# The router's transposes and products computed in the cross attention instead of the experts

### Which function is being tuned?

```python
y1 = _ln(x + _mha(x, in_proj_w, in_proj_b, out_proj_w, out_proj_b), ln1_g, ln1_b)
...
gates = jax.nn.softmax(xf @ wg, axis=-1)       # xf: 4096 tokens x 128, wg: 128 x 8
idx = jnp.argmax(gates, axis=-1)
mask1 = jax.nn.one_hot(idx, E, dtype=x.dtype)
loc = jnp.sum((jnp.cumsum(mask1, 0) - 1.0) * mask1, -1).astype(jnp.int32)
keep = loc < cap
```

### Which lines change?

The router's weights `wg` are loaded with the weights of the cross attention. For each round v, once its four tiles are normalized, the cross attention turns them into the PSUM tile psO (`turn_normed`), ScalarE scales and keeps them (`evacuate_normed`; the own tile in `own_T`, the other three in a slot of xT), TensorE multiplies them by `wg` into psO (`route`), and ScalarE copies the logits to SBUF (`keep_logits`). Five of the eight rounds are handled in the loop, three rounds behind (LATE = 3), one ahead of the gathering, and two among the heads of the gathering. The experts begin with the maximum, reading the logits from SBUF. Three tiles of the cross attention's bias rows now lie in the memory of `meet`.

```diff
+    LATE = 3
...
+    brest = meet[:, 0, 0:4].rearrange("p t c -> p (t c)").bitcast(F32)
+    bhigh, bmid = (meet[:, 1, 2 * k:2 * k + 2].rearrange("p t c -> p (t c)") for k in range(2))
...
             def turn_o(j):
...
+                if j >= LATE - 1:
+                    pe.wait_ge(s["logits_sb"], min(j - LATE + 2, TB - LATE))
...
+            def turn_normed(v):
+
+                pe.wait_ge(s["normed"], v + 1)
+                pe.wait_ge(s["oT"], v + 2 if v + LATE < TB else TB)
+                if v:
+                    pe.wait_ge(s["logits_sb"], v)
+                for l in range(L):
+                    mm = pe.transpose(psO[:, l * P:(l + 1) * P], places_of(Y, v)[:, l], ident[:])
+                mm.then_inc(s["vT_ps"], 1)
+
+            def route(v):
+
+                pe.wait_ge(s["vT"], 2 * (v + 1))
+                for l in range(L):
+                    mm = pe.matmul(psO[:, l * E:(l + 1) * E], own_T[:, v] if l == 0 else xT[:, (v + LATE + 2) % XTS, l],
+                                   wg[:], start=True, stop=True, skip_group_check=True)
+                mm.then_inc(s["logits"], 1)
...
                 count(4 * j)
                 if j + 1 < TB:
                     project(j + 1, range(0, 2))
+                if j >= LATE:
+                    turn_normed(j - LATE)
                 count(4 * j + 1)
                 if j + 1 < TB:
                     project(j + 1, range(2, L))
+                if j >= LATE:
+                    route(j - LATE)
                 count(4 * j + 2)
...
             turn_o(TB - 1)
+            turn_normed(TB - 3)
+            route(TB - 3)
             gather(0)
             output(TB - 1)
             for h in range(1, H):
                 gather(h)
+                if h == 2:
+                    turn_normed(TB - 2)
+                if h == 3:
+                    route(TB - 2)
+                if h == 9:
+                    turn_normed(TB - 1)
+                if h == 10:
+                    route(TB - 1)
...
         @block.scalar
...
+                if j >= LATE + 2:
+                    act.wait_ge(s["logits"], j - LATE - 1)
                 act.activation(xT[:, j % XTS].rearrange("p l c -> p (l c)"), psX[:], ACT.Copy).then_inc(s["xT"], 1)
...
+            def evacuate_normed(v):
+                act.wait_ge(s["vT_ps"], v + 1)
+                act.activation(own_T[:, v], psO[:, 0:P], ACT.Identity, bias=scale1[:, 1:2], scale=scale1[:, 0:1])\
+                    .then_inc(s["vT"], 1)
+                act.wait_ge(s["y_ps"], min(v + 2, TB))
+                act.activation(xT[:, (v + LATE + 2) % XTS, 1:L].rearrange("p l c -> p (l c)"), psO[:, P:L * P], ACT.Identity,
+                               bias=scale1[:, 1:2], scale=scale1[:, 0:1]).then_inc(s["vT"], 1)
+
+            def keep_logits(v):
+                act.wait_ge(s["logits"], v + 1)
+                act.activation(places_of(logits, v), psO[:, 0:L * E].rearrange("p (l e) -> p l e", l=L), ACT.Copy)\
+                    .then_inc(s["logits_sb"], 1)
...
             for j in range(TB):
+                if j >= LATE:
+                    evacuate_normed(j - LATE)
                 exponentials(j)
+                if j >= LATE:
+                    keep_logits(j - LATE)
                 if j + 1 < TB:
                     evacuate_qkv(j + 1)
...
-def experts(nc, V, YS, ident, scale1, scale2, router):
+def experts(nc, V, YS, ident, own, logits, scale2, router):
...
-            turn(0)
-            for g in range(groups):
-                if g + 1 < groups:
-                    turn(g + 1)
-                pe.wait_ge(s["yT"], g + 1)
-                for k in range(GR):
-                    t = g * GR + k
-                    mm = pe.matmul(psG[:, t * E:(t + 1) * E], tile(g, k), wg[:], start=True, stop=True,
-                                   skip_group_check=True)
-                mm.then_inc(s["logits"], 1)
...
         @block.gpsimd
...
-            pool.wait_ge(s["yT_ps"], TB // GR)
             pool.tensor_tensor(V[:, 0:TB], V[:, 0:TB], row(0), ALU.mult).then_inc(s["own"], 1)
...
         @block.vector
...
-            dve.wait_ge(s["logits"], groups)
-
-            dve.tensor_reduce(mx[:], G, AX.X, ALU.max).then_inc(s["router"], 1)
+            dve.tensor_reduce(mx[:], logits[:], AX.X, ALU.max).then_inc(s["router"], 1)
             dve.wait_ge(s["router"], 1)
-            dve.tensor_tensor(lg[:], G, per(mx[:]), ALU.subtract).then_inc(s["router"], 1)
+            dve.tensor_tensor(lg[:], logits[:], per(mx[:]), ALU.subtract).then_inc(s["router"], 1)
```

More of the change, by code:

```diff
@@ L103, in __init__ @@
         self.win, self.wout, self.biases = tile("m_win", [P, 3 * D]), tile("m_wout", [P, D]), tile("m_biases", [P, 4 * D])
-        self.upto = tile("m_upto", [P, P], BF16)
+        self.upto, self.wg = tile("m_upto", [P, P], BF16), tile("m_wg", [P, E])
         self.w = w
@@ L110, in loads @@
                 (self.biases[:, 3 * D:4 * D], w["m_bout"].broadcast_to([P, D])),
-                (self.win[:], w["m_win"]), (self.wout[:], w["m_wout"]), (self.upto[:], w["upto"])]
+                (self.win[:], w["m_win"]), (self.wout[:], w["m_wout"]), (self.upto[:], w["upto"]),
+                (self.wg[:], w["e_wg"])]
 def load_and_normalize(nc, w, V, X, XN, ident, side, scale1, scale2, bias, joined, joined_b, later):
@@ L317, in __init__ @@
     def __init__(self, tile, w, joined, joined_b):
-        self.wg, self.earlier, self.first = tile("e_wg", [P, E]), tile("e_earlier", [P, NT]), tile("e_first", [P, E])
+        self.earlier, self.first = tile("e_earlier", [P, NT]), tile("e_first", [P, E])
         self.upper, self.ones = tile("e_upper", [P, P]), tile("e_ones", [P, P])
@@ L324, in loads @@
         w = self.w
-        return [(dst[:], w[name]) for dst, name in ((self.wg, "e_wg"), (self.earlier, "earlier"), (self.first, "first"),
+        return [(dst[:], w[name]) for dst, name in ((self.earlier, "earlier"), (self.first, "first"),
                                                     (self.upper, "upper"), (self.ones, "ones"))] + \
@@ L1723, with cross_attention @@
 CAP = B * N // E
-def cross_attention(nc, XN, Y, ident, w, weights, sc, qk_parts, qst, kst, kparts, vparts, ksel, vsel, later):
+def cross_attention(nc, XN, Y, ident, w, weights, sc, qk_parts, qst, kst, kparts, vparts, ksel, vsel, scale1, own_T, logits,
+                    later):
     BITS = 32
     XTS = 4
+    LATE = 3
     with ExitStack() as ctx:
         m = Memory(nc, ctx, "m_")
-        win, wout, biases, upto = weights.win, weights.wout, weights.biases, weights.upto
-        brest = m.sb("brest", [P, 4 * D])
-        bhigh, bmid = m.sb("bhigh", [P, 4 * D], BF16), m.sb("bmid", [P, 4 * D], BF16)
+        win, wout, biases, upto, wg = weights.win, weights.wout, weights.biases, weights.upto, weights.wg
         brows, ones = m.sb("brows", [P, 4 * D], BF16), m.sb("ones", [P, P], BF16)
@@ L1760, in cross_attention @@
             pn pv half_o o oT_ps oT y_ps y stats mv var rstd shift normed limit met counted rejected above need ranked
-            tied taken placed places chosen zeros meet key key_sb val val_sb later""".split()}
+            tied taken placed places chosen zeros meet key key_sb val val_sb vT_ps vT logits logits_sb later""".split()}
         block = ctx.enter_context(nc.Block())
@@ L1933, in keep_keys @@
                 act.activation(ksel[own(h), h // 2], psKey[h % 2][own(h), :], ACT.Copy).then_inc(s["key_sb"], 1)
-            act.activation(bhigh[:], biases[:], ACT.Copy).then_inc(s["bhigh"], 1)
+            act.activation(bhigh, biases[:], ACT.Copy).then_inc(s["bhigh"], 1)
             evacuate_x(0)
@@ L1939, in _ @@
             act.wait_ge(s["brest"], 1)
-            act.activation(bmid[:], brest[:], ACT.Copy).then_inc(s["bmid"], 1)
+            act.activation(bmid, brest, ACT.Copy).then_inc(s["bmid"], 1)
             act.activation(brows[32:33], brest[32:33], ACT.Copy).then_inc(s["brows"], 1)
@@ L1956, in _ @@
             evacuate_o(TB - 1)
+            evacuate_normed(TB - 3)
+            keep_logits(TB - 3)
             keep_keys(0)
@@ L1961, in _ @@
                 keep_keys(h)
+                if h == 2:
+                    evacuate_normed(TB - 2)
+                if h == 3:
+                    keep_logits(TB - 2)
                 if h == 7:
                     normalize(TB - 1)
+                if h == 9:
+                    evacuate_normed(TB - 1)
+                if h == 10:
+                    keep_logits(TB - 1)
         @block.gpsimd
@@ L1971, in _ @@
             pool.wait_ge(s["bhigh"], 1)
-            pool.tensor_tensor(brest[:], biases[:], bhigh[:], ALU.subtract).then_inc(s["brest"], 1)
+            pool.tensor_tensor(brest, biases[:], bhigh, ALU.subtract).then_inc(s["brest"], 1)
             pool.wait_ge(s["bmid"], 1)
@@ L2172, in _ @@
             dve.tensor_tensor(X[:], X[:], Y[:, 0:TB], ALU.add)
-def experts(nc, V, YS, ident, scale1, scale2, router):
+def experts(nc, V, YS, ident, own, logits, scale2, router):
     GR = 4
```

(34 more changed lines are left out.)

### What does the profiler show before the change?

How to read it: one execution, slowest core, us unless ns; L and a number is a source line. 1 busy time by engine, 2 the same in 40 slices (tenths; PEclk the granted TensorE clock), 3 DMA queues, 4 the chain that set the end, 5 groups by cost and what they waited for, 6 DMA issues and landing times. The chain is left out here.

```text
span 1297.8 us, 43214 instructions; the slowest of 8 cores (1290.5 to 1297.8 us)
## 1 busy us (share of the span) xinstructions
PE 1084.7 (84%) x16917; PEld 772.4 (60%) x16917; DVE 954.3 (74%) x2480; ACT 768.1 (59%) x1833; POOL 549.1 (42%) x907
## 2 busy tenths in 40 slices
PE   2837767789997823799995899999999999999985
PEld 1625656456655611466662567777777777777764
DVE  5169988767760485799973888888888988888851
ACT  1122422366664102699981687887888877887862
POOL 2123441011111011000002887887878878887840
PEclk9878869689987666799996999999999999999995
DMA  8355000000000003624303112122122122111100
GB/s 237 64 82 81 2 1 4 22 4 4 5 4 2 1 0 100 177 85 137 106 2 124 38 32 84 32 64 86 31 66 84 35 63 84 51 51 30 32 23 11
DMA packets 51398, 69.54 MB, mean 54 GB/s; under 512 B 12848, under 2 KB 43066, under 8 KB 50252
## 3 DMA queue, kind: packets, MB, share of 16 engines
q1 hardware_dynamic: 50884, 66.55, 18.8%
q10 hardware_dynamic: 312, 0.22, 0.1%
HBM read 46.58 MB, written 4.13 MB: 39 GB/s over the span
## 5 line engine op out<-in xcount | busy, mean ns | idle before, releaser
L894 POOL TENSOR_TENSOR w_turned<-w_tc,w_tsn 128x512 f32<-128x512 f32 x120 | 152.7, 1273 | 8.4 <-DVE w_tsn L769 8.2
L1407 ACT ACTIVATE a_prT<-a_psE 128x512 f32<-128x512 f32 (+1 forms) x192 | 100.9, 579 | 67.8 <-PE a_psE L1250 63.5
L518 PE MATMUL w_psQK<-w_wqkv,w_xsT 128*128 128x512 f32 x240 | 128.7, 619 | 10.0 <-DVE w_tsn L769 9.3
L691 ACT ACTIVATE w_pr<-w_psS,w_nmax 128x64 f32<-128x64 f32 x480 | 111.3, 315 | 42.2 <-DVE w_nmax L784 41.6
L922 POOL TENSOR_TENSOR w_qk<-w_turned,w_rn 128x512 f32<-128x512 f32 x120 | 128.0, 1066 | 8.0
L1696 DVE CUSTOM_DVE_ANT_0 c_z<-c_ps,c_bt 128x1024 f32<-128x1024 f32 x80 | 97.5, 1220 | 17.7 <-PE c_ps L1598 14.6
L1670 ACT ACTIVATE c_pr<-c_z,c_nmax 128x1024 f32<-128x1024 f32 x80 | 92.2, 1153 | 21.9 <-DVE c_nmax L1696 16.5
L766 DVE TENSOR_TENSOR w_tc<-w_psQK,w_rot 128x512 f32<-128x512 f32 x120 | 81.7, 681 | 15.2 <-ACT w_sq L659 14.7
L659 ACT ACTIVATE w_sq<-w_psQK 128x512 f32<-128x512 f32 x120 | 72.1, 601 | 35.0 <-PE w_psQK L518 33.5
L1610 PE MATMUL c_ps<-ident,c_pr 128*128 128x128 f32 x640 | 89.1, 283 | 0.3 <-ACT c_prT L1662 0.3
L769 DVE TENSOR_TENSOR w_tsn<-w_psQK,w_rot 128x256 f32<-128x256 f32 x240 | 89.2, 413 | 0.0
(11 more groups left out here) (349 smaller groups left out, 2878.6 us busy)
## 6 DMA issues: line engine op xcount, KB each, us to landing
c_bt<-bias SPq DMA_DIRECT2D x16, 768.0 KB, 6.5
w_vs<-w_v SPq DMA_DIRECT2D x120, 96.0 KB, 2.1
w_wqkv<-Wqkv_dram SPq DMA_DIRECT2D x5, 1536.0 KB, 7.0
w_wo<-Wo_dram SPq DMA_DIRECT2D x6, 512.0 KB, 3.9
w_vs<-w_v SPq DMA_DIRECT2D x96, 32.0 KB, 1.9
V<-x_dram SPq DMA_DIRECT2D x4, 512.0 KB, 6.1
ln_w1T<-e_w1T_dram SPq DMA_DIRECT2D x1, 2048.0 KB
ln_w<-e_w_dram SPq DMA_DIRECT2D x1, 2048.0 KB
```

Of the source, the lines that this page charges most:

```text
L518: pe.matmul(psQK[:], xsT[:, WIN + t * P:WIN + (t + 1) * P], wqkv[:, b, u, 0:2 * GW], start=True, stop=True)\
L691: e = act.activation(pr[:, n % PR, c, keys], psS[:, c, keys], ACT.Exp, bias=nmax[:, n % 2, c, f:f + 1])
L894: pool.tensor_tensor(turned[:, n % 3], tc[:, n % 2].rearrange(flat), tsn[:, n % 2].rearrange(flat), ALU.add)\
L1407: act.activation(prT[:, j % 2, u, 0:width], psE[n % BANKS][:, 0:width], ACT.Exp).then_inc(s["probs"], 1)
```

### How long did it take before?

| | before |
|---|---|
| time, median of 3 runs | 1361.89 us (1301.56 to 1383.99) |
| the profiled execution, time | 1299.6 us |
| the profiled execution, span of the slowest core | 1297.8 us |
| TensorE busy | 1084.7 us (84%) |
| VectorE busy | 954.3 us (74%) |
| ScalarE busy | 768.1 us (59%) |
| GpSimd busy | 549.1 us (42%) |
| granted TensorE clock, mean of the cores | 0.902 to 0.907 |

### What was expected?

TensorE was taken to bound the experts' start and VectorE the cross attention's loop. The terms -20.5 + 1 + 2.5 + 2.5 = -14.5 us, from the profiled 1299.6 us, led to a forecast of 1286 us, range 1275 to 1352 us.

### Faster or slower?

The kernel now needs 1.4% less time.

| | before | after |
|---|---|---|
| time, median of 4 runs | 1331.72 us (1299.25 to 1383.99) | 1281.53 us (1281.21 to 1293.34) |
| the profiled execution | 1299.6 us | 1281.21 us |
| TensorE busy | 1084.7 us | 1070.2 us |
| VectorE busy | 954.3 us | 957.9 us |
| granted TensorE clock, mean of the cores | 0.902 to 0.907 | 0.913 to 0.919 |

The ratio of the comparison is 0.9858, with a 95% interval of 0.9834 to 0.9882: about 18.5 us of 1300 less, a gain clear of noise and under 2%. Some runs have one die at a lower clock and take longer (up to 1383.99 us before, 1293.34 us after), so the two medians stand further apart (50 us) than the kernels do; the ratio leaves such runs out.

A forecast was written before the change was run, and what follows sets the result against it.

The forecast's parts named there:

- a sum of -14.5 us: Whole kernel: -20.5 + 1 + 2.5 + 2.5 us, 1.1% of the profiled 1299.6 us.
- the sum had 5: Cost of the moved work in the cross attention: +2.5 us in the loop and +2.5 us behind it.
- The range up to 1352 us: Whole kernel: 1275 to 1352 us, upper end set by earlier repeated runs spreading from 1301.56 to 1383.99 us.
- The wait in the experts, -20.5 us: Start of the experts: the router's maximum no longer waits 21.2 us for TensorE's products and starts at once, -20.5 us.
- One us for a colder TensorE at the answers: Experts: without the router work in front, TensorE may run the first answers longer at low clock, +1 us.
- The loop of the cross attention, +2.5 us: Cross attention loop, bound by VectorE: the added router work delays five rounds by 0.5 us each, +2.5 us.
- the count behind the router's products comes late by some tenths: Cross attention loop: the count following the added products is late, five rounds at 0.5 us, +2.5 us.
- the 1.3 us taken for a round of 8.3 us: Cross attention loop: a round takes about 8.3 us and leaves TensorE about 1.3 us, spent waiting for VectorE's comparison.
- The added work just about fills TensorE: Cross attention loop: about 1.4 us of added work at full clock against about 1.3 us TensorE has left per round.
- Behind the loop, +2.5 us: After the cross attention loop: two of three remaining steps, 1.4 to 2 us each, partly covered, +2.5 us.
- The strongest way to the other side, 1309 us,: Cross attention: TensorE limits the loop at low clock, 30 us added against 20.5 saved, about 1309 us.
- the eight steps: Cross attention: router's transposes and products, 2.8 us each at low clock plus 1 us for the turn through ScalarE.

### Why was the prediction right in direction and wrong in size?

The prediction was a sum of -14.5 us on the profiled 1299.6 us, written down as 1286 us. The measured ratio of 0.9858 is about -18.5 us, with an interval of about 3 us to either side. The main cause is that VectorE no longer waits 21.2 us for TensorE at the start of the experts. Of that, 2.9 us came back because GpSimd's work now runs beside VectorE's, and the moved work cost about 1.3 us where the sum had 5.

- **What the figure was set against (missed).** The sum started from the profiled execution, 1299.6 us, while the listed time of before was the median of 1361.89 us. Read against that median, 1286 us is a forecast of -76 us, four times what the change does; this step, the number to start from, is the one that failed most. The sum behind it was -14.5 us, and only the ratio measures that. That the measured median, 1281.53 us, lies near 1286 us says little, as the repeated times of the kernel before alone spread over 85 us. The range up to 1352 us was widened for the same spread and said nothing of the change.
- **The wait in the experts, -20.5 us (right).** This is the main cause of the outcome. The router's maximum waited 21.2 us for TensorE and now waits 0.9 us for the barrier; the stretch ahead of it went from 24.3 to 3.4 us. With the experts of before put back and the work in the cross attention kept, the wait was 21.2 us again and the kernel took 1300.43 us, a ratio of 0.9995 to before.
- **One us for a colder TensorE at the answers (wrong mechanism).** The stretch behind the maximum did lose 2.9 us, but not to the clock, since the answers are made as fast as before (first to last product 24.6 us, before 24.65). GpSimd's scaling of V, formerly inside the wait, now runs beside VectorE's subtraction and comparison, which took 2149 and 2449 ns instead of 424 and 425. With GpSimd held back until the choices were written they took 424 ns each, and 2.7 of the 2.9 us came back in this stage; the whole kernel, at 1280.12 us, is not told apart by it. The Trainium skill, "SBUF — State Buffer", section "Who interferes with whom", says that a VectorE instruction with two SBUF inputs contends with a GpSimd instruction that reads SBUF, and that one with at most one such input, outside the two-port modes, does not. This case's traces agree: the two slowed instructions read two SBUF tiles, while the maximum over one SBUF tile took 419 ns beside GpSimd's scaling, and with GpSimd held back the product with one operand in PSUM stayed at 1.23 us and the sum with one operand at 1.94 us beside the same GpSimd work.
- **The loop of the cross attention, +2.5 us (mis-sized: -0.1 us between the marks, at most 0.5 us in all).** The step that failed is "the count behind the router's products comes late by some tenths", in five rounds. VectorE waited 0.2 us for a count between 120 and 175 us, no more than before (0.5 us). Four of the five rounds took 79.5 us with their neighbours, after 79.6; the fifth lies in the ranking, which grew by 0.6 us in all. There was more room than the 1.3 us taken for a round of 8.3 us: the rounds are 11.4 us long, and TensorE stood idle for 9.3 of 48 us on core 1, about 2.2 us in each. Its wait for VectorE's comparison went from 5.2 to 0.4 us. Part of the room came from the clock, which I had held fixed: on core 1, from 120 to 168 us, it was 0.94 where it had been 0.86, and TensorE was busy 41.64 us with 356 matmuls where it had been busy 38.69 us with 295. With the added work left out the clock was 0.86 again. "The added work just about fills TensorE" was right of this place of TensorE's order and not of its time: with the added transposes and products issued twice, the loop took 85.75 us, ranking and gathering 10.9 us more, and the kernel 1300.65 us, though with the work once TensorE still stood idle for 6.4 of 48 us.
- **Behind the loop, +2.5 us (mis-sized: +1.3 us).** Ranking 17.8 to 18.4 us and gathering 29.8 to 30.5 us; without the added work both were back at 17.8 and 29.8 us. TensorE is the busier engine of the gathering (30.13 of 32 us), but it had waited for VectorE's one-hot rows between the heads, and part of the work went into that: between 184 and 224 us this wait of its matmuls went from 5.5 to 1.5 us.
- **The local attention, no term (missed: -2.25 us).** It runs the same instructions and took 187.7 us after 190.0. The granted clock from 240 to 380 us was 0.95 to 0.96 on the eight cores, and 0.93 to 0.94 before. Six kernels have a profile. The four with the added work ahead of this stage took 187.7, 187.0 (router's work in both places), 188.0 (the added work doubled, read from 257 to 397 us as the stage began later) and 188.3 us (GpSimd held back), at 0.94 to 0.98; the two without it took 190.0 and 189.0 us, at 0.93 to 0.95. So length and clock go together, and the kernels with the added work are the faster ones. That the added work keeps the clock up into this stage is not shown. Each kernel gives one profile here, and single cores of one profile differ by 5 us (188.2 to 193.2 in one of them), so the cause stays open.
- **The strongest way to the other side, 1309 us,** had each of the eight steps exposed at half clock with its turn through ScalarE. It did not come about with the work done once. With the router's transposes and products issued twice, that very chain took over: in the last round the clock was 0.50, and VectorE waited 2.77 us for one count.

The parts, from the stages: -20.9 (wait) + 2.9 (GpSimd beside VectorE) + 1.3 (ranking and gathering) - 0.1 (loop) - 2.25 (local attention) = -19.05 us, and the other stages make it -18.85 us, beside -18.4 us between the profiled executions. Without the local attention, of which the cause is open, -16.8 us remain, and the ratio's interval, -15.3 to -21.6 us, holds both.

### What carries over to other kernels?

When a stage begins with one engine waiting for another, that wait can be won nearly whole, and work moved into a loop that another engine limits can be nearly free as long as it takes only idle time: here 21 us went for 1.3 us. How near the edge it is, a doubled copy tells: the second helping cost about 18 us. Read the length of a round from the trace before saying what room it has; here 11.4 us had been taken for 8.3. When a wait goes, look at what the other engines used to do during it; here GpSimd's work fell on VectorE's chain and took 2.9 us back. And say which number a forecast starts from: where the repeated times spread by 6%, a difference or a ratio is the forecast.

### What did the runs show of the hardware that was not expected?

VectorE's subtraction over 128x256 f32 with both inputs in SBUF took 2149 ns beside a GpSimd multiply of 2.34 us, and 424 ns without it; each such instruction ended about 0.3 us behind GpSimd's, while GpSimd's own took 2.34 to 2.40 us in either case. So the two did not share evenly: by these times VectorE stood until GpSimd, which had started first both times, was nearly or wholly through. The Trainium skill, "SBUF — State Buffer", section "SBUF: two separate sides", calls the pair of ports that the two engines share an exclusive lock, held for the whole instruction by whichever starts first. These times agree with it.

More work on TensorE did not cost its busy time in proportion: in one stretch of 12 us of the loop 98 matmuls were busy for 10.47 us at clock 1.00, where 76 had been busy for 10.19 us at 0.86. The Trainium skill, "TensorE: Matmul & The Clock Gate", section "What's actually happening", has the clock follow how busy the array has lately been, between 1.2 and 2.4 GHz. The loop agrees up to one helping: on core 1 from 120 to 168 us the mean granted clock was 0.86 with TensorE busy 38.69 of 48 us, 0.94 with the added work (41.64 us), and 0.86 with that work left out again (38.73 us). With the work doubled it was 0.86 too, though TensorE was busy 44.86 us. In the doubled kernel's last round, with no projection, it fell to 0.50.
